# Reordering the setup of a token-and-attention tower: load order, quantisation on GpSimd, Gram product first, narrow first queries

## What was changed

In SyncE's queue the weight rows (`wqkv_rows`, 768 KB) now come in two halves ahead of both token loads. VectorE takes the maximum of the convolution weights first, then the scale of the embeddings; GpSimd quantises the convolution weights, VectorE the embedding weights; the table products follow behind the one-hot columns of the first sequence. TensorE forms the Gram product ahead of the first embedding, its product with u between the first and the second, and all of the third and fourth embeddings before the first projections are done (the fourth goes to another bank). The first queries are projected in three parts, 256, 256 and 512 columns wide, and the first scores wait for the first of them. The product for the norm of the output weights moves behind the first scores. The helpers that evict k and q now take the columns as parameters, which is left out below.

```diff
...
-        EMBED_BANKS = (0, 1, 0, WORK)
-        FIRST_HEAD = {"dk0": WORK, "dk1": TRANS, "dq0": 2, "dq1": TRANS + 1}
+        EMBED_BANKS = (0, 1, 0, 2)
+        FIRST_HEAD = {"k0": (WORK, 0, HALF), "k1": (TRANS, HALF, SEQ), "q0": (1, 0, HALF // 2),
+                      "q1": (WORK, HALF // 2, HALF), "q2": (TRANS + 1, HALF, SEQ)}
...
+            def quantise_conv():
+                w, q = conv_sb[0:VOCAB, :, :].rearrange("p k d -> p (k d)"), quant[0:VOCAB, D:3 * D]
+                pool.wait_ge(setup_dve, SETUP_CONV)
+                pool.tensor_scalar(q, w, qs[0:VOCAB, 6:7], ROUND, ALU.mult, ALU.add).then_inc(conv_quant, 1)
+                pool.wait_ge(conv_quant, 1)
+                pool.tensor_scalar(q, q, ROUND, qs[0:VOCAB, 4:5], ALU.subtract, ALU.mult).then_inc(conv_quant, 1)
+                pool.wait_ge(conv_quant, 2)
+                pool.tensor_tensor(q, q, w, ALU.subtract).then_inc(conv_quant, 1)
+                pool.wait_ge(conv_quant, 3)
+                pool.tensor_tensor(q, w, q, ALU.add).then_inc(conv_quant, 1)
+            quantise_conv()
...
                          conv.rearrange("(o k) d -> o (k d)", o=1).partition_broadcast(P)).then_inc(conv_loaded, 16)
+            for half in range(2):
+                rows = slice(6 * half, 6 * half + 6)
+                sp.dma_start(wr_sb[:, rows, :], wqkv_rows[:, rows, :]).then_inc(rows_loaded[half], 16)
             def tokens(b):
...
-            sp.dma_start(wr_sb, wqkv_rows).then_inc(rows_loaded, 16)
...
-            for done in range(SETUP_DIAG + 1, SETUP_TABLES - 2, 2):
-                pe.wait_ge(setup_dve, done)
-                keep_warm(3)
-            pe.wait_ge(setup_dve, SETUP_TABLES)
-            for c in range(2):
-                pe.wait_ge(one_hot_ready, c + 2)
-                embed(c).then_inc(h_mm, 1)
-            pe.wait_ge(rows_loaded, 16)
+            keep_warm(12, DH)
+            pe.wait_ge(setup_dve, SETUP_EMB_SCALE)
+            keep_warm(12, DH)
...
+                if t % 6 == 0:
+                    pe.wait_ge(rows_loaded[t // 6], 16)
...
+            pe.wait_ge(one_hot_ready, 2)
+            pe.wait_ge(setup_dve, SETUP_TABLES)
+            embed(0).then_inc(h_mm, 1)
+            pe.wait_ge(u_loaded, 16)
+            pe.wait_ge(setup_act, 1)
+            pe.matmul(gu_ps, gram_sb, u_sb[:, 0:1], start=True, stop=True).then_inc(setup_pe, 1)
+            pe.wait_ge(one_hot_ready, 3)
+            embed(1).then_inc(h_mm, 1)
...
-            embed(2, 0, 2)
+            embed(2).then_inc(h_mm, 1)
+            pe.wait_ge(setup_dve, SETUP_PRODUCTS)
+            pe.matmul(sums_ps, ones[:, :], norm_sb[:, 18:20], start=True, stop=True).then_inc(setup_pe, 1)
+            pe.wait_ge(one_hot_ready, 6)
+            embed(3, 0, 3)
...
-            pe.wait_ge(u_loaded, 16)
-            pe.wait_ge(setup_act, 2)
-            pe.matmul(gu_ps, gram_sb, u_sb[:, 0:1], start=True, stop=True).then_inc(setup_pe, 1)
+            embed(3, 3, 4).then_inc(h_mm, 1)
...
-            def project_twice(kind, k, bank):
-                which, c = "qk".index(kind[1]), int(kind[2])
-                return pe.matmul(ps[:, bank, :], twice_sb[:, which, k, :], xt[:, c * HALF:(c + 1) * HALF], start=True, stop=True)
+            def project_twice(which, k, bank, first, end):
+                return pe.matmul(ps[:, bank, 0:end - first], twice_sb[:, "qk".index(which), k, :], xt[:, first:end],
+                                 start=True, stop=True)
...
-            for kind, bank in FIRST_HEAD.items():
-                pe.wait_ge(xt_done, int(kind[2]) + 1)
-                if kind == "dq1":
-                    embed(2, 2, 4).then_inc(h_mm, 1)
-                project_twice(kind, 0, bank).then_inc(first_mm, 1)
-                if kind == "dk0":
-                    pe.wait_ge(setup_dve, SETUP_PRODUCTS)
-                    pe.matmul(sums_ps, ones[:, :], norm_sb[:, 18:20], start=True, stop=True).then_inc(setup_pe, 1)
-            pe.wait_ge(wout_loaded, 32)
-            for j in range(H // 2):
-                last = pe.matmul(v_ps, wo_sb[:, j, :], u_sb[:, 1 + j:2 + j], start=j == 0, stop=j == H // 2 - 1)
-            last.then_inc(setup_pe, 1)
-            def rest_of_setup():
-                pe.wait_ge(one_hot_ready, 6)
-                embed(3).then_inc(h_mm, 1)
+            for kind, part in FIRST_HEAD.items():
+                pe.wait_ge(xt_done, 2 if part[1] == HALF else 1)
+                if kind == "q1":
+                    pe.wait_ge(first_lo, 1)
+                project_twice(kind[0], 0, *part).then_inc(first_mm, 1)
+            def output_norm():
+                pe.wait_ge(wout_loaded, 32)
+                for j in range(H // 2):
+                    last = pe.matmul(v_ps, wo_sb[:, j, :], u_sb[:, 1 + j:2 + j], start=j == 0, stop=j == H // 2 - 1)
+                last.then_inc(setup_pe, 1)
+            def output_norm_rows():
...
-                        pe.wait_ge(first_lo, 4)
+                        output_norm_rows()
+                        pe.wait_ge(first_lo, 5)
...
                         pe.wait_ge(h_ready, 3)
+                    if k == 0 and t == 1:
+                        pe.wait_ge(h_ready, 4)
                     if k == 1 and t in (0, 4):
...
-                    rest_of_setup()
+                    output_norm()
...
-                    pe.wait_ge(h_ready, 4)
...
-            for c in range(2):
-                embedded(c)
+            act.wait_ge(setup_pe, 2)
+            act.activation(gram_sb, gram_ps, ACT.Copy).then_inc(setup_act, 1)
+            embedded(0)
+            act.wait_ge(setup_pe, 3)
+            act.activation(norm_sb[:, 0:1], gu_ps, ACT.Copy).then_inc(setup_act, 1)
+            embedded(1)
...
-            act.wait_ge(setup_pe, 2)
-            act.activation(gram_sb, gram_ps, ACT.Copy).then_inc(setup_act, 1)
+            embedded(2)
...
-            act.wait_ge(setup_pe, 3)
-            act.activation(norm_sb[:, 0:1], gu_ps, ACT.Copy).then_inc(setup_act, 1)
...
-            for j, (kind, bank) in enumerate(FIRST_HEAD.items()):
-                if kind == "dq1":
-                    embedded(2)
+            for j, (kind, part) in enumerate(FIRST_HEAD.items()):
...
-                if kind == "dq0":
+                if kind == "q0":
...
-                high_twice(kind, 0, bank).then_inc(first_hi, 1)
+                high_twice(kind[0], 0, *part).then_inc(first_hi, 1)
+            embedded(3)
...
-            def rest_of_setup():
-                embedded(3)
-                act.wait_ge(setup_pe, 6)
-                act.activation(norm_sb[:, 14:18], u2_ps, ACT.Copy).then_inc(setup_act, 1)
...
+                    if i == 1:
+                        act.wait_ge(setup_pe, 6)
+                        act.activation(norm_sb[:, 14:18], u2_ps, ACT.Copy).then_inc(setup_act, 1)
...
-            dve.wait_ge(setup_pe, 1)
-            link(dve.tensor_reduce(qs[0:VOCAB, 1:2], top[0:VOCAB, :], AXX, ALU.max))
-            scale(0)
-            quantise(emb_sb[0:VOCAB, :], quant[0:VOCAB, 0:D], 0)
...
-            quantise(conv_flat, quant[0:VOCAB, D:3 * D], 1)
-            for k in range(2):
-                link(dve.tensor_tensor(table[0:VOCAB, k, :], quant[0:VOCAB, 0:D],
-                                       quant[0:VOCAB, D * (k + 1):D * (k + 2)], ALU.mult))
-            assert count[0] == SETUP_TABLES
+            assert count[0] == SETUP_CONV
+            dve.wait_ge(setup_pe, 1)
+            link(dve.tensor_reduce(qs[0:VOCAB, 1:2], top[0:VOCAB, :], AXX, ALU.max))
+            scale(0)
+            assert count[0] == SETUP_EMB_SCALE
+            quantise(emb_sb[0:VOCAB, :], quant[0:VOCAB, 0:D], 0)
...
+            dve.wait_ge(conv_quant, 4)
+            for k in range(2):
+                link(dve.tensor_tensor(table[0:VOCAB, k, :], quant[0:VOCAB, 0:D],
+                                       quant[0:VOCAB, D * (k + 1):D * (k + 2)], ALU.mult))
+            assert count[0] == SETUP_TABLES
...
+            def column(i):
+                return norm_sb[:, i:i + 1]
+            def ratio(i, sums):
+                link(dve.reciprocal(column(22 + i), sums[:, 1:2]))
+                link(dve.tensor_tensor(column(24 + i), sums[:, 0:1], column(22 + i), ALU.mult))
...
+                if g == 0:
+                    dve.wait_ge(u_loaded, 16)
+                    dve.wait_ge(setup_act, 2)
+                    link(dve.tensor_tensor(column(18), column(0), u_sb[:, 0:1], ALU.mult))
+                    link(dve.tensor_tensor(column(19), column(0), column(0), ALU.mult))
+                    assert count[0] == SETUP_PRODUCTS
...
-            def column(i):
-                return norm_sb[:, i:i + 1]
-            def ratio(i, sums):
-                link(dve.reciprocal(column(22 + i), sums[:, 1:2]))
-                link(dve.tensor_tensor(column(24 + i), sums[:, 0:1], column(22 + i), ALU.mult))
-            dve.wait_ge(u_loaded, 16)
-            dve.wait_ge(setup_act, 3)
```

(54 more changed lines are left out.)

## The computation

```python
h = relu(conv(fake_quant(emb_weight)[x], fake_quant(conv_weight)))     # 2 x 1024 tokens, 128 wide, context 2
# fake_quant: scale = max|w| / 127; w + (round(w / scale) * scale - w)
Wq = w_qkv / sig(w_qkv, u_qkv) * sigma_qkv                             # sig: one step of power iteration
q, k, v = split(layernorm(h) @ Wq.T)                                   # 8 heads of 64
attn = softmax(where(eye, -max, q @ k.T * exp(temperature)))
h = h + (attn @ v) @ Wo.T + b_out                                      # Wo normalised as Wq is
h = h + experts(layernorm(h))                                          # grouped mixture of experts
```

## Where the time went without the edit

| what | us |
|---|---|
| median of three runs | 489.64 |
| profiled execution, its own time | 490.05 |
| its span | 488.2 |
| TensorE (PE) busy in the span | 476.9 (98%) |
| VectorE (DVE) busy | 419.5 (86%) |
| ScalarE (ACT) busy | 362.2 (74%) |
| GpSimd (POOL) busy | 304.1 (62%) |
| first embedding starts | 10.67 |
| Gram product on TensorE | 14.32 to 17.16 |
| first scores start on TensorE | 24.90 |
| first maximum (VectorE) starts | 26.21 |
| fourth embedding on TensorE | 26.01 to 27.85 |
| second maximum starts | 32.33 |

### Its profile

One profiled execution on the slowest core, in us unless ns is written; L12 is line 12 of the kernel. 1 busy time (PEld: TensorE's weight loads), 2 busy tenths in 40 slices (PEclk: granted clock), 3 DMA queues, 4 the chain that ended last, 5 costly groups with the idle time before them and its releaser, 6 DMA issues.

```text
span 488.2 us, 11517 instructions
## 1 busy us (share of the span) xinstructions
PE 476.9 (98%) x3902; PEld 411.6 (84%) x3902; DVE 419.5 (86%) x708; ACT 362.2 (74%) x688; POOL 304.1 (62%) x363
## 2 busy tenths in 40 slices
PE   8999999999999999999999999999999999999896
PEld 8865788888988898888788998899888988889786
DVE  6569989989998898889988999889988999978556
ACT  1468787887788778877888688878887788684463
POOL 2223797888668866884468857885688656754100
PEclk9999999999999999999999999999999999999899
DMA  6500029432943295362622592349234933000003
GB/s 224 232 1 0 1 45 216 98 87 59 201 97 86 49 199 109 87 137 47 130 62 70 104 203 52 87 94 203 59 86 84 202 70 87 1 1 3 3 3 89
DMA packets 29485, 44.80 MB, mean 92 GB/s; under 512 B 3200, under 2 KB 21120, under 8 KB 29184
## 3 DMA queue, kind: packets, MB, share of 16 engines
q1 hardware_dynamic: 28896, 43.96, 38.8%
q10 hardware_dynamic: 544, 0.26, 0.2%
HBM read 6.46 MB, written 1.05 MB: 15 GB/s over the span
## 4 chain that ended last, share of the span: by engine, by line
PE 87%; DVE 8%; POOL 2%; ACT 2%; issue 1%; DVEq 0%; POOLq 0%; ACTq 0%
PE ps L741 24%; PE ps L725 21%; PE ps L707 11%; PE ps L708 11%; PE ps L639 5%; PE ps L788 3%; PE ps L634 2%; PE ps L933 2%; PE ps L911 2%; DVE neg_max L1491 1%; DVE pt_lo L1475 1%; PE ps L900 1%; PE ps L645 1%; PE ps L596 1%; POOL x L481 1%
## 5 line engine op out<-in xcount | busy, mean ns | idle before, releaser
L1475 DVE TENSOR_TENSOR pt_lo<-ps,pt_hi 128x512 fp32r<-128x512 f32 x256 | 163.5, 680 | 1.6 <-ACT pt_hi L1125 1.6
L1491 DVE TENSOR_REDUCE neg_max<-ps 128x1 f32<-128x1024 f32 x128 | 156.6, 1223 | 9.2 <-PE ps L712 5.4
L1125 ACT ACTIVATE pt_hi<-ps 128x512 fp32r<-128x512 f32 x256 | 138.9, 596 | 31.2 <-PE ps L725 31.1
L454 POOL TENSOR_SCALAR probs<-probs,inv_sum 128x1024 f32<-128x1024 f32 x128 | 144.6, 1130 | 26.7 <-POOL inv_sum L451 26.7
L741 PE MATMUL ps<-pt_hi,v_slot 128*128 128x256 f32 x512 | 149.9, 324 | 0.0
L1145 ACT ACTIVATE probs<-ps,neg_max 128x1024 f32<-128x1024 f32 x128 | 142.4, 1113 | 6.6 <-DVE neg_max L1491 4.8
L725 PE MATMUL ps<-ident,probs 128*128 128x128 f32 x1024 | 133.1, 273 | 0.6 <-DVE pt_lo L1475 0.5
L725 PEld LDWEIGHTS ps<-ident,probs 128*128 128x128 f32 x1024 | 117.0, 140 | 14.6 <-POOL probs L454 0.7
L741 PE MATMUL ps<-pt_lo,v_slot 128*128 128x256 f32 x512 | 127.7, 282 | 0.0
L451 POOL TENSOR_TENSOR inv_sum<-row_sum,powers 128x1 f32<-128x1 f32 x128 | 70.7, 552 | 88.5 <-ACT probs L1145 88.5
L741 PEld LDWEIGHTS ps<-pt_hi,v_slot 128*128 128x128 f32 x512 | 96.8, 189 | 9.6 <-issue 9.6
(11 more groups left out here) (149 smaller groups left out, 411.2 us busy)
## 6 DMA issues: line engine op xcount, KB each, us to landing
q_st<-arena SPq DMA_DIRECT2D x28, 256.0 KB, 3.7
k_hi<-arena SPq DMA_DIRECT2D x28, 256.0 KB, 5.1
k_lo<-arena SPq DMA_DIRECT2D x28, 256.0 KB, 5.3
v_slot<-v_all SPq DMA_DIRECT2D x14, 512.0 KB, 4.7
arena<-arena SPq DMA_DIRECT2D x28, 256.0 KB, 5.4
f_sb<-in_f SPq DMA_DIRECT2D x2, 1024.0 KB, 10.1
x<-in_tok SPq DMA_DIRECT2D x2, 512.0 KB, 7.4
w_slot<-in_w_pairs SPq DMA_DIRECT2D x8, 128.0 KB, 2.0
```

The source lines that it names most:

```text
L454: pool.tensor_scalar(probs[:, t % 4, :], probs[:, t % 4, :], inv_sum[:, t % 4:t % 4 + 1], 1.0, ALU.mult, ALU.mult).then_inc(norm_done, 1)
L1125: act.activation(dst, ps[:, transposes_bank(t, a, drain), :].rearrange("p (j c) -> p j c", c=P), ACT.Copy).then_inc(hi_done, 1)
L1475: dve.tensor_tensor(pt_lo[at], ps[:, transposes_bank(t, a, drain), :].rearrange("p (j c) -> p j c", c=P), pt_hi[at].bitcast(F32), ALU.subt ...
L1491: dve.tensor_reduce(neg_max[:, t % 4:t % 4 + 1], ps[:, SCORES + 2 * (t % 2):SCORES + 2 * (t % 2) + 2, :].rearrange("p a c -> p (a c)"), AX ...
```

## Timing with the edit

Run time stayed within half a per cent, up by 0.47%.

The changed kernel takes 491.6 us (median of 20 runs, 490.16 to 496.96) against 489.62 before (20 runs, 489.0 to 490.54): a ratio of 1.0047 with a 95% interval of 1.0031 to 1.0063, so it is slower by about 2.0 us. The profiled execution took 491.56 us (before 490.05), its span is 489.6 us (before 488.2). The two profiled executions differ by less than the medians, and one reason is in their traces: the kernel before had its granted clock at 0.50 (1.2 GHz) for more than 3 us from about 454.7 us on, after TensorE had idled for 1.77 us; the changed kernel idled for 1.75 us at the same place and kept it at 1.00.

What follows compares the result with a forecast made beforehand. The prediction took one serial setup chain, from tokens and table to first scores, to bound the kernel where the change acts. Its terms, +0.95 - 1.55 - 0.5 = -1.1 us, gave 488.5 us, range 487.2 to 490.1.

Steps and rivals of the forecast that it cites:

- The tokens land at about 9.8 us with the weight rows ahead of them: First token load in the setup: with the weight rows' bytes ahead of it, landing at about 9.8 us instead of 8.0.
- The quantisation of the convolution weights on GpSimd is hidden: Setup, GpSimd: quantising the convolution weights should be hidden under the wait for tokens, one-hot halves and table products.
- The first embedding starts at 11.6, 0.95 us later than before: Setup: tokens, one-hot halves (0.48 us each), then table products (0.62 together) start the embedding near 11.6 instead of 10.67: +0.95 us.
- From embedding to first scores 1.55 us less, by early query scales and 256 columns: Embedding to first scores: scale ready, 256 columns not 512, copy and low part about 0.4 us each: about -1.55 us.
- Behind the first scores 0.5 us less: After first scores: fourth embedding (1.8 us of TensorE) gone, output norm (about 0.9) added, VectorE and ScalarE partly limiting: -0.5 us.
- A shift of the first scores reaches the end: From first scores to kernel end: everything behind is fed by a TensorE 98% busy, so a shift should reach the end.
- The way to slower: Row loads share the queue badly: tokens after 11 us, embedding near 13, about 490.8 us; slower by over 0.2%: chance 0.15.

## Looking back

### Why the prediction was wrong

The forecast was 488.5 us, faster by 1.1; the kernel took 491.6, slower by 2.0. The main cause is TensorE's own program ahead of the first embedding: 24 warm-up calls of 0.22 us each (products whose results nobody reads) and, behind them, the Gram product of 2.9 us. The kernel before had 21 such calls, which ended at 10.15 us, and the embedding right behind them; the change put the Gram product in between. This held the first embedding to 12.78 us although its tables were ready at 11.03. Leaving out the second twelve warm-up calls alone let it start at 11.30, moved the last score maximum from 435.94 to 434.57 us and brought the kernel from 491.6 to 489.89 us. The second cause is a wait behind the first scores: ScalarE copied the output norm's rows behind the first value eviction, and one of VectorE's three small norm operations then ran into GpSimd's product on the probabilities and took 1.05 us instead of 0.16. With that copy one place earlier alone the kernel took 490.45 us, and with both edits 488.09, which is 1.4 us under the 489.47 of the kernel before, measured beside it.

Point by point:

- **The tokens land at about 9.8 us with the weight rows ahead of them.** They landed at 9.4. Right, and with this change not what the embedding waited for: with the first tokens ahead of the weight rows again, the tables were ready at 10.96 instead of 11.03, and the embedding did not come earlier (13.78).
- **The quantisation of the convolution weights on GpSimd is hidden.** It ended at 9.82 us, and VectorE was busy with the one-hot columns until 10.5. Right here, though not free: with the tokens there earlier, the two one-hot halves ran beside it and took 1.69 us instead of 0.98, which used up most of the gain.
- **The first embedding starts at 11.6, 0.95 us later than before.** This is the step that failed. It summed the waits for data (tokens, one-hot columns, tables) and took TensorE as free. The time of 24 warm-up calls behind a small product at 4.5 us, plus 2.9 us of Gram product, was in the diff and never added up: by the chain of waits 4.9 + 5.3 + 2.7 = 12.9, by the timeline 12.78. The delay was 2.11 us. With twelve calls fewer, data is the limit again, and the delay is 0.63, so the data term of 0.95 was itself 0.3 too large.
- **From embedding to first scores 1.55 us less, by early query scales and 256 columns.** It was 14.23 us and became 12.78: 1.45 less. The mechanism was right: from the embedding to the end of the second key half's low part it took 12.2 us in both kernels, and from there to the first scores 2.02 before and 0.58 after. The sum was loose: a copy and a low part of 0.4 each behind 22.9 end at 23.7, 1.15 under the 24.85 of before, and 1.55 comes out only if the copy runs beside the key's low part. It did (24.15 to 24.62, beside 24.29 to 24.98), and one low part of 0.47 us was left behind it.
- **Behind the first scores 0.5 us less.** From first scores to second maximum it took 8.10 us instead of 7.43, 0.67 more. Two things were left out. The low part of the last 512 query columns, ahead of the first maximum, starts 0.97 us behind the first scores instead of 0.18, as the queries now come in three parts; the maximum starts 1.76 us behind the scores instead of 1.31. And the order on ScalarE put the norm copy behind the first values. With the copy earlier that stretch took 6.70 us, 0.73 less than before: the fourth embedding's move is worth what was counted, once the new wait is gone.
- **A shift of the first scores reaches the end.** The second maximum was 1.33 us late, the projection near 49 us 1.35. The shift stayed there to 67 us, was 1.67 at the maximum near 70 us and 1.68 at the last one, near 435. So it reaches the end, and 0.3 us joins it near 70 us; with the twelve calls left out and the copy earlier, the same 0.3 us is lost there (1.35 us ahead of the kernel before, then 1.03), so it belongs to neither of the two causes, and its own stays open. The end of the span was only 1.4 us late; there the spans do not compare like with like, as the profiled execution before had its granted clock at 0.50 near 457 us, and the changed one at 1.00. The medians differ by 2.0 us; the 0.3 us beyond the last maximum was not traced.
- **The way to slower.** It named tokens that land after 11 us, an embedding near 13 and a time of 490.8 us. The embedding did start near 13 as it said, and the time was near that, but the tokens had landed at 9.4: it was TensorE's program and not the queue, so that is luck.

The rule of the SBUF page fits the second cause. The Trainium skill ("SBUF — State Buffer", section "Who interferes with whom") says that a VectorE instruction with two inputs in SBUF contends with a GpSimd instruction that reads SBUF. By that rule the trace agrees: the square, with two SBUF inputs, began at 30.81 inside GpSimd's product (30.74 to 31.86) and ended with it, and took 0.16 us when it ran ahead of it.

### What to carry to other kernels

When work moves ahead of a stage, add up the program of each engine up to that stage, the fillers too, and not only the arrival of the data: here the data was ready 1.75 us before the engine. A count of warm-up products should be fitted to the wait that it fills, and be cut when real work moves into that wait. A tiny operation of VectorE on the chain is worth placing where no long GpSimd operation runs: moving one copy by one place on ScalarE moved all that follows by 1.25 us.

### What the runs showed of the hardware that was not expected

- **Half as wide was not faster.** The warm-up products behind the small product have 64 columns in the changed kernel and 128 in the one before. Two passes take 0.22 us in either: 48 of 64 columns took 5.31 us (0.111 each), and the embedding's of 128 columns are listed at 0.22 for two. So halving the moving columns saved nothing. Each product has a weight load of 128 columns, 192 ns in both; that the load sets the pace was not tried by itself.
- **TensorE's start pace changes between executions while the granted clock is shown as 1.00.** Up to about 4 us a weight load takes up to 333 ns and the windows show 7 warm-up products in a microsecond, afterwards 192 ns and 11. In the changed kernel the step came at about 4.5 us, with the first tokens loaded ahead of the weight rows only past 6 us. The Trainium skill ("TensorE: Matmul & The Clock Gate", section "What's actually happening") says that the number of products that run at the lower clock at the start varies between runs of the same kernel. Steps at 4.5 and past 6 us fit that, but the granted clock in their windows is 1.00 throughout and the two differ in load order too, so these traces do not show that it is the clock.
- **Some operations, not all, are slower beside each other in the setup.** The first quantising operation on the embedding weights took 0.48 us beside GpSimd's second (6.91 to 8.06 us) and 0.28 before the change; the next one, of the same size and within the same GpSimd operation, took 0.29. That GpSimd operation took 1.15 us where its first, of the same size, took 0.47. What decides between them was not tried.
